# Zero matmuls among the first rows, split first loads, nine groups of rows and a last spread in other PSUM banks, in an attention-pooling kernel on eight cores

## Chip, cores, metric

One Trainium2 chip, 8 cores. The time is the device time of the slowest core in microseconds (us). Each core works on 64 of the 512 batch rows and no core talks to another.

## What is computed

```python
att_input = concatenate([x, cand, x * cand], axis=-1)   # x [512, 200, 128], cand [512, 128]
h = att_input @ W1 + b1                                 # W1 [384, 128]
h = where(h >= 0, h, a * h)
scores = (h @ W2 + b2)[..., 0]
scores = where(mask, scores, -inf)
weights = softmax(scores, axis=-1)                      # over 200 tokens
y = einsum('bt,btd->bd', weights, x)                    # [512, 128]
```

## The kernel before

For one row the hidden layer is one matrix: `w_eff = w1a + w1c * cand` (W1 is split in w1a, w1b, w1c), and `w1b . cand + b1` is a bias. `x` lies with its 128 features on the partitions. The rows are taken in three units: a pair (2 rows, one PSUM bank of hidden values), a quad (4 rows, one for each quadrant of 32 partitions), a group (one or two quads whose scores are kept together). There are 6 groups of 8 rows (0 to 5) and 4 of 4 rows (6 to 9).

All orders are written out by hand, one program per engine:

- **TensorE** (lines 412 to 532): `hidden_pair` (L422, two records per row because of float32) multiplies `w_eff` with `x`; `x_dots` (L444) and `relu_dots` (L454) add up the scores of a group in `s_bank` (the last group in `last_scores`, a bank of hidden values); `spread_weights` (L476) copies the softmax weights of each row to 128 partitions into `w_banks`. In the loop a group is: two quads hidden, x_dots(k), relu_dots(k), spread_weights(k-1). Ahead of it stand 6 matmuls of zeros (L494) and `constants()` (L486, L488). At the end one matmul (L531) adds up the totals.
- **VectorE** (L306, L318, L326): `build_row` makes `w_eff` of 12 quads, of which 8 read w1a from PSUM (`w1a_ps`, in the fourth bank of `w_banks`) and 4 from SBUF; `mask_and_max(k)` takes the maximum of a group's scores and frees `s_bank` for x_dots(k+1); `weighted_sums(k, g)` multiplies the spread weights with `x` and frees a bank of `w_banks` for the next spread. At the end reciprocal (L402) and product (L405).
- **ScalarE** (L241, L250, L260): `relus` of each pair, the mask, the exponentials `exps_of(k)`.
- **GpSimd** (L184, L188, L193, L200 to L210): `w_eff` of 4 quads, the masks, and `cut(k)`, which splits the exponentials of groups 0 to 5 in three bfloat16 parts that their spread reads.
- **Loads**: SyncE issues `first` (w1a, w1c, cand) and eight chunks of `x` (L169, L173), ScalarE's queue `second` and `mask` (L264, L265).

The spread of group 0 overwrites `w1a_ps`, so TensorE waits there for all builds that read it:

```python
if r == 0 and k >= 1:
    pe.wait_ge(weights_used, sums_done(k - 1, g))
if r == 0 and k == 0 and g == QUAD - 1:
    pe.wait_ge(built, len(PSUM_QUADS) * QUAD)
```

Of the kernel before, what the change touches and what calls it, by code (L numbers as in the profile page):

```python
# [7 lines left out]
ROWS = BATCH // CORES  # L8
P = 128
# [4 lines left out]
FULL_GROUPS, SHORT_GROUPS = 6, 4  # L14
GROUPS = FULL_GROUPS + SHORT_GROUPS
GROUP_QUADS = [PLACES] * FULL_GROUPS + [1] * SHORT_GROUPS
FULL_ROWS = FULL_GROUPS * PLACES * QUAD
GROUP_START = [sum(GROUP_QUADS[:k]) for k in range(GROUPS)]
CUT_GROUPS = FULL_GROUPS
# [3 lines left out]
X_CHUNKS = [2, 2, 4, 4, 8, 12, 16, 16]  # L23
X_STARTS = [sum(X_CHUNKS[:i]) for i in range(len(X_CHUNKS))]
PAIR = 2
# [3 lines left out]
WARM_UPS = 6  # L29


POOL_QUADS = [3, 6, 9, 12]
DVE_QUADS = [q for q in range(QUADS) if q not in POOL_QUADS]
SBUF_ROWS = 2
PSUM_QUADS = [0, 1, 2, 4, 5, 7, 8, 10]
MASK_AFTER = 2
# [5 lines left out]
FIRST = {"w1a": H, "w1c": H, "cand": ROWS}  # L42
SECOND = {"w1b": H, "w2_row": H, "b1": 1, "w2": 1, "a": 1, "b2": 1,
          "place": PLACES, "place_of_column": PLACES * USED, "less_high": 1, "less_middle": 1,
          "row_at": PLACES * QUAD}
# [12 lines left out]
SECOND_AT, SECOND_COLS = columns(SECOND)  # L58


def build(nc, x_in, first_in, second_in, mask_in, out):
# [3 lines left out]
    with ExitStack() as ctx:  # L65
# [8 lines left out]
        w_eff = sb("w_eff", [P, ROWS, H])  # L74
        first = sb("first", [P, FIRST_COLS])
        second = sb("second", [P, SECOND_COLS])
        mask = sb("mask", [P, GROUPS, TOKENS], u8)
# [5 lines left out]
        const_weights = sb("const_weights", [P, PLACES, USED])  # L83
# [25 lines left out]
        bias_ps, const_ps, w1a_ps = w_banks[:, 0, 0:ROWS], w_banks[:, 1, 0:GROUPS], w_banks[:, QUAD - 1, 0:H]  # L109
        last_scores = h_bank[PAIRS % H_BANKS]  # L110
        totals_ps = h_bank[(PAIRS - 2) % H_BANKS][:, 0:ROWS]

        def of(name):
            return first[:, FIRST_AT[name]] if name in FIRST_AT else second[:, SECOND_AT[name]]
# [12 lines left out]

        def row_of(k, r, g):
            return (GROUP_START[k] + r) * QUAD + g

        def places_of(k, g):

            return w_banks[:, g, 0:GROUP_QUADS[k] * TOKENS].rearrange("p (r t) -> p r t", t=TOKENS)

# [13 lines left out]
        first_loaded, second_loaded, mask_loaded = sem("first_loaded"), sem("second_loaded"), sem("mask_loaded")  # L148
        zeros_set, scores_cleared = sem("zeros_set"), sem("scores_cleared")
        w1a_copied, bias_summed, bias_ready = sem("w1a_copied"), sem("bias_summed"), sem("bias_ready")  # L150
        wx_ready = sem("wx_ready")
        x_weights_ready, w2_scaled, w2_placed = sem("x_weights_ready"), sem("w2_scaled"), sem("w2_placed")
        const_summed, const_ready, ones_set = sem("const_summed"), sem("const_ready"), sem("ones_set")
# [13 lines left out]
        @block.sync  # L167
        def _(sp):
            sp.dma_start(first[:, :], first_in).then_inc(first_loaded, 16)  # L169
            for i, n in enumerate(X_CHUNKS):  # L170
                rows = slice(X_STARTS[i], X_STARTS[i] + n)
                at = slice(X_STARTS[i] * P * TOKENS, (X_STARTS[i] + n) * P * TOKENS)
                sp.dma_start(x[:, rows, :], x_in[at].rearrange("(p n t) -> p n t", p=P, t=TOKENS)  # L173
                             ).then_inc(x_loaded[i], 16)
            sp.wait_ge(y_ready, 1)
            sp.dma_start(out, y[:, :]).then_inc(stored, 16)
            sp.wait_ge(stored, 16)
# [3 lines left out]
        def _(pool):  # L181
            def build_w(quad):
# [6 lines left out]
                                        of("w1a").unsqueeze(1).to_broadcast([P, QUAD, H]),  # L189
# [24 lines left out]
            nc.gpsimd.memset(x_weights[:, :, :], 0.0).then_inc(zeros_set, 1)  # L214
# [12 lines left out]
            build_w(12)  # L227
            cut(2)
            cut(3)
            masks(slice(7, GROUPS))  # L230
# [5 lines left out]
        def _(act):  # L236
# [9 lines left out]
            def mask_for(k):  # L246
                act.wait_ge(mask_scaled, 1 if k < 2 else 2 if k < 4 else 3 if k < 7 else 4)
                if k == 0:
                    act.wait_ge(const_ready, 1)
# [13 lines left out]

            act.dma_start(second[:, :], second_in).then_inc(second_loaded, 16)  # L264
            act.dma_start(mask[:, :, :], mask_in).then_inc(mask_loaded, 16)  # L265
            act.wait_ge(first_loaded, 16)
            nc.scalar.copy(w1a_ps, of("w1a")).then_inc(w1a_copied, 1)  # L267
            act.wait_ge(second_loaded, 16)
            nc.scalar.activation(w2_lin[:, :], of("w2"), ACT.Copy, scale=of("a")).then_inc(w2_scaled, 1)
            act.wait_ge(bias_summed, 1)  # L270
            nc.scalar.activation(bias[:, :], bias_ps, ACT.Identity, bias=of("b1")).then_inc(bias_ready, 1)
# [3 lines left out]
            act.wait_ge(bias_ready, 1)  # L275
            relus(0)
            nc.scalar.activation(const_weights[:, :, :].rearrange("p r u -> p (r u)"), of("place_of_column"), ACT.Copy,
                                 scale=w2_lin[:, :]).then_inc(w2_placed, 1)
# [3 lines left out]
            relus(1)  # L282
            relus(2)
            nc.scalar.activation(ones_at[:, :, :], of("place").unsqueeze(2).to_broadcast([P, PLACES, P]), ACT.Copy
                                 ).then_inc(ones_set, 1)
            for pair in range(3, PAIRS):
                relus(pair)
                quad = pair // QUAD_PAIRS
                if pair % QUAD_PAIRS == QUAD_PAIRS - 1:
                    if MASK_AFTER <= quad < MASK_AFTER + GROUPS:  # L290
                        mask_for(quad - MASK_AFTER)
                    if quad == MASK_AFTER + GROUPS:
                        nc.scalar.activation(whole_ones_at[:, :, :],
                                             of("place").unsqueeze(2).to_broadcast([P, PLACES, P]),
                                             ACT.Copy).then_inc(ones_set, 1)
                if quad <= 12 and pair % QUAD_PAIRS == QUAD_PAIRS - 1 and quad % 2 == 0 and quad >= 2:
                    exps_of(quad // 2 - 1)
                elif pair in (27, 29, 31):
                    exps_of({27: 6, 29: 7, 31: 8}[pair])
            exps_of(GROUPS - 1)  # L300
# [3 lines left out]
        def _(dve):  # L304
            def build_row(row, w1a):
                nc.vector.scalar_tensor_tensor(w_eff[:, row, :], of("w1c"), of("cand")[:, row:row + 1], w1a,  # L306
                                               ALU.mult, ALU.add).then_inc(built, 1)

            def build_w(quad):
                for row in range(quad * QUAD, (quad + 1) * QUAD):  # L310
                    build_row(row, w1a_ps if quad in PSUM_QUADS else of("w1a"))
# [10 lines left out]
            def weighted_sums(k, g):  # L322
                dve.wait_ge(spread, spread_done(k, GROUP_QUADS[k] - 1, g))
                for r in range(GROUP_QUADS[k]):
                    row = row_of(k, r, g)
                    done = nc.vector.tensor_tensor_reduce(  # L326
                        product[:, r * QUAD + g, :], places_of(k, g)[:, r, :], x[:, row, :], scale=1.0, scalar=0.0,
# [3 lines left out]
            nc.vector.memset(const_ps, 0.0)  # L331
            nc.vector.memset(s_bank[:, 0:TOKENS], 0.0).then_inc(scores_cleared, 1)
            nc.vector.memset(all_ones[:, :], 1.0)
            dve.wait_ge(first_loaded, 16)
            for row in range(SBUF_ROWS):
                build_row(row, of("w1a"))
# [5 lines left out]
            for i, part in enumerate(("w1a", "w1c")):  # L342
                nc.vector.tensor_tensor_reduce(product[:, i, 0:H], of(part), of("w2_row"), scale=of("a"), scalar=0.0,
# [4 lines left out]

            def x_weights_of(into, cands):
                return nc.vector.tensor_scalar(into, cands.unsqueeze(3).to_broadcast([*cands.shape, PARTS]),  # L350
                                               wx[:, 1:2], wx[:, 0:1], ALU.mult, ALU.add)

# [6 lines left out]
            build_w(2)  # L359
            build_w(4)  # L360
            dve.wait_ge(const_summed, 1)
            nc.vector.tensor_scalar(row_const[:, :], const_ps, of("b2"), None, ALU.add).then_inc(const_ready, 1)
            build_w(5)
# [8 lines left out]
            mask_and_max(5)  # L372
            weighted_sums(4, 0)
            weighted_sums(4, 1)
            weighted_sums(4, 2)
            mask_and_max(6)
            weighted_sums(4, 3)
            weighted_sums(5, 0)
            weighted_sums(5, 1)
            mask_and_max(7)  # L380
            weighted_sums(5, 2)
            weighted_sums(5, 3)
            totals_full = totals_at[:, 0:FULL_ROWS].rearrange("p (k s) -> p k s", s=PLACES * QUAD)
            nc.vector.tensor_tensor(totals_full, totals[:, 0:FULL_GROUPS].unsqueeze(2).to_broadcast(totals_full.shape),
                                    of("row_at").unsqueeze(1).to_broadcast(totals_full.shape), ALU.mult)
# [5 lines left out]
            mask_and_max(9)  # L391
            for g in range(QUAD):
                weighted_sums(8, g)
            dve.wait_ge(exp_ready, GROUPS)
            totals_short = short(totals_at)
            nc.vector.tensor_tensor(totals_short, totals[:, FULL_GROUPS:].unsqueeze(2).to_broadcast(totals_short.shape),
# [191 lines left out]
```

## Time and profile before

| | us |
|---|---|
| three runs | 61.73, 61.66, 61.52 (median 61.66) |
| the profiled execution | 61.05 |
| its span on the slowest core (core 3) | 59.0 |
| spans of the eight cores | 57.2 to 59.0 |
| busy on core 3: TensorE / VectorE / ScalarE / GpSimd | 50.2 / 41.3 / 34.0 / 25.5 |

The span runs from a core's first to its last instruction. Between span and time of the profiled execution lie 2.05 us. Rows below are `start us, us, engine line op out<-in xcount [idle before <-what ended it]`.

### The profile page before, as it was taken

The page shows a single profiled execution, that of the slowest core. Times are in us where ns is not written, and L with a number is a line of the kernel's source. Part 1 is how long each engine was busy: PE and PEld are TensorE (multiplying, and loading weights), DVE is VectorE, ACT ScalarE, POOL GpSimd, SP SyncE. Part 2 cuts the span into 40 slices and gives each one's busy share as a digit, 9 for nine tenths or more (in the row PEclk, how much of TensorE's full clock was granted, in tenths as well). Part 3 has the DMA queues.
Part 4 walks back from the last instruction along what each step waited for, and adds up shares of the span by engine and source line. Part 5 has one row for each costly group of instructions (what it writes and reads, how often), then busy time and mean ns, then how long its engine had stood idle before and what let it go on. Part 6 is the DMA issues. An engine that isn't in the chain of part 4 may idle for free.

```text
span 59.0 us, 1466 instructions; the slowest of 8 cores (57.2 to 59.0 us)
## 1 busy us (share of the span) xinstructions
PE 50.2 (85%) x498; PEld 34.5 (58%) x498; DVE 41.3 (70%) x211; ACT 34.0 (58%) x103; POOL 25.5 (43%) x42
## 2 busy tenths in 40 slices
PE   1970859999999999999979999997999779997910
PEld 0310838969579569669629958763555454555600
DVE  3003999807159769999978998995960894689760
ACT  0803045576939969959956739996369465433000
POOL 6001954970007899899974850580580000000000
PEclk9999999999999999999999999999999999998555
DMA  0499799999999999850000000000000000000001
GB/s 0 46 265 226 230 265 299 328 341 319 299 334 304 364 347 312 315 231 23 11 0 0 0 0 0 0 11 0 0 0 0 0 6 0 11 0 0 0 0 22
DMA packets 1735, 7.24 MB, mean 123 GB/s; under 512 B 320, under 2 KB 960, under 8 KB 1344
## 3 DMA queue, kind: packets, MB, share of 16 engines
q1 hardware_dynamic: 1440, 6.75, 37.2%
q10 hardware_dynamic: 288, 0.40, 2.4%
q8 instruction: 4, 0.07, 0.4%
q14 instruction: 3, 0.02, 0.1%
HBM read 7.12 MB, written 0.03 MB: 121 GB/s over the span
## 4 chain that ended last, share of the span: by engine, by line
PE 45%; POOL 20%; DMA 12%; DVE 11%; issue 4%; ACT 2%; SPq 1%; ACTq 0%; DVEq 0%; POOLq 0%
PE h_bank L422 25%; DMA x<-x_in 12%; PE w_banks L476 6%; PE s_bank L444 5%; PE s_bank L454 5%; DVE product L326 4%; POOL w_eff L188 4%; POOL w_eff L184 4%; POOL parts L210 3%; POOL less L203 3%; DVE w_eff L306 3%; POOL middle L205 3%; DVE neg_score L318 2%; POOL high L200 2%; ACT exps L260 2%
## 5 line engine op out<-in xcount | busy, mean ns | idle before, releaser
L422 PE MATMUL h_bank<-x,w_eff 128*128 128x200 f32 x128 | 28.5, 372 | 2.9 <-DMA x<-x_in 2.8
L422 PEld LDWEIGHTS h_bank<-x,w_eff 128*128 128x128 f32 x128 | 23.3, 207 | 7.4 <-issue 4.1
L241 ACT ACTIVATE relu<-h_bank,bias 128x200 f32<-128x200 f32 x64 | 22.8, 431 | 7.6 <-PE h_bank L422 7.4
L326 DVE CUSTOM_DVE_ANT_0 product<-w_banks,x 128x200 f32<-128x200 f32 x64 | 19.2, 360 | 4.2 <-PE w_banks L476 4.2
L306 DVE SCALAR_TENSOR_TENSOR w_eff<-first 128x128 f32<-128x128 f32 x18 | 8.2, 512 | 4.0 <-DMA first<-first_in 4.0
L306 DVE SCALAR_TENSOR_TENSOR w_eff<-first,w_banks 128x128 f32<-128x128 f32 x30 | 8.1, 340 | 0.0
L444 PE MATMUL s_bank<-x,x_weights 128*6 128x200 f32 x120 | 6.8, 334 | 1.1 <-DVE neg_max L318 1.1
L200 POOL TENSOR_SCALAR high<-exps,second 128x200 f32<-128x200 bf16 x6 | 2.6, 432 | 10.4 <-ACT exps L260 10.4
L260 ACT ACTIVATE exps<-neg_score,neg_max 128x200 f32<-128x200 f32 x10 | 4.6, 464 | 4.1 <-DVE neg_max L318 4.1
L454 PE MATMUL s_bank<-relu,relu_weights 128*6 128x200 f32 x120 | 6.7, 333 | 0.0
L318 DVE CUSTOM_DVE_ANT_0 neg_score<-s_bank,mask_add 128x200 f32<-128x200 f32 x9 | 3.3, 364 | 4.4 <-PE s_bank L454 2.8
L184 POOL TENSOR_TENSOR w_eff<-first 128x512 f32<-128x512 f32 x4 | 4.2, 1061 | 4.2 <-ACT w_banks L267 4.1
L250 ACT ACTIVATE mask_add<-mask_add,row_const 128x200 f32<-128x200 f32 x10 | 4.7, 474 | 2.0 <-POOL mask_add L193 2.0
L326 DVE DVE_READ_ACCUMULATOR2_ANT weighted<- 128x1 f32 x64 | 5.3, 82 | 0.0
L188 POOL TENSOR_TENSOR w_eff<-w_eff,first 128x512 f32<-128x512 f32 x4 | 5.1, 1268 | 0.3
L444 PEld LDWEIGHTS s_bank<-x,x_weights 128*6 128x6 f32 x120 | 2.3, 86 | 4.0 <-DVE neg_max L318 1.9
L476 PE MATMUL w_banks<-exps,whole_ones_at 2*128 2x200 f32 x32 | 4.2, 429 | 0.4 <-ACT exps L260 0.3
L454 PEld LDWEIGHTS s_bank<-relu,relu_weights 128*6 128x6 f32 x120 | 2.9, 88 | 2.2 <-issue 0.7
L203 POOL TENSOR_TENSOR less<-exps,high 128x200 f32<-128x200 f32 x6 | 3.7, 614 | 0.5
L210 POOL TENSOR_TENSOR parts<-less,middle 128x200 f32<-128x200 f32 x6 | 3.7, 612 | 0.5
L494 PE MATMUL h_bank<-zeros 128*128 128x512 bf16 x6 | 2.7, 630 | 1.3 <-POOL zeros L213 1.3
L476 PEld LDWEIGHTS w_banks<-exps,whole_ones_at 2*128 2x128 f32 x32 | 2.8, 204 | 1.6 <-issue 1.6
(46 smaller groups left out, 26.3 us busy)
## 6 DMA issues: line engine op xcount, KB each, us to landing
x<-x_in SPq DMA_DIRECT2D x2, 1600.0 KB, 21.5
x<-x_in SPq DMA_DIRECT2D x1, 1200.0 KB, 15.4
x<-x_in SPq DMA_DIRECT2D x2, 400.0 KB, 8.4
x<-x_in SPq DMA_DIRECT2D x1, 800.0 KB, 10.7
x<-x_in SPq DMA_DIRECT2D x2, 200.0 KB, 5.9
mask<-mask_in ACTq DMA_DIRECT2D x1, 250.0 KB, 6.2
first<-first_in SPq DMA_DIRECT2D x1, 160.0 KB, 4.6
second<-second_in ACTq DMA_DIRECT2D x1, 142.0 KB, 4.8
```

The lines of the kernel that those rows point to most:

```text
L184: nc.gpsimd.tensor_tensor(w_eff[:, rows, :], of("w1c").unsqueeze(1).to_broadcast([P, QUAD, H]), of("cand")[:, rows].unsqueeze(2).to_broadc ...
L188: nc.gpsimd.tensor_tensor(w_eff[:, rows, :], w_eff[:, rows, :], of("w1a").unsqueeze(1).to_broadcast([P, QUAD, H]), ALU.add).then_inc(pool_ ...
L203: nc.gpsimd.tensor_tensor(less[:, :], whole, high[:, :], ALU.add).then_inc(less_ready, 1)
L210: nc.gpsimd.tensor_tensor(kept, less[:, :], middle[:, :], ALU.add).then_inc(parts_ready, 1)
L241: done = nc.scalar.activation(relu[:, row, :], h_bank[pair % H_BANKS][:, i * TOKENS:(i + 1) * TOKENS], ACT.Relu, bias=bias[:, row:row + 1])
L260: nc.scalar.activation(exps[:, k % 2, :], neg_score[:, k % 2, :], ACT.Exp, scale=-1.0, bias=neg_max[:, k % 2:k % 2 + 1], accum_out=totals[ ...
L306: nc.vector.scalar_tensor_tensor(w_eff[:, row, :], of("w1c"), of("cand")[:, row:row + 1], w1a, ALU.mult, ALU.add).then_inc(built, 1)
L326: done = nc.vector.tensor_tensor_reduce(product[:, r * QUAD + g, :], places_of(k, g)[:, r, :], x[:, row, :], scale=1.0, scalar=0.0, op0=AL ...
L422: done = nc.tensor.matmul(h_bank[pair % H_BANKS][:, i * TOKENS:(i + 1) * TOKENS], w_eff[:, row, :], x[:, row, :], start=True, stop=True)
L444: nc.tensor.matmul(scores(k, g), x_weights[:, row, :], x[:, row, :], start=(r == 0), stop=False)
L454: done = nc.tensor.matmul(scores(k, g), relu_weights[:, r, :], relu[:, row_of(k, r, g), :], start=False, stop=(r == n - 1))
L476: nc.tensor.matmul(w_banks[:, g, r * TOKENS:(r + 1) * TOKENS], ones[at, r, :], weights[at], start=True, stop=True).then_inc(spread, 1)
```

## The change

- 9 matmuls of zeros ahead of the first pair (6 before) and 5 between the first and the second pair, all into `h_bank[1]`.
- w1a has a load of its own, `second` is cut in two (`second`, `third`), the mask in two (groups 0 and 1 first; the rest behind the sixth chunk of `x` on SyncE's queue), `x` comes in ten chunks.
- Groups: seven of 8 rows and two of 4. Only groups 0 to 5 are cut; group 6 (8 rows) is spread in float32.
- GpSimd builds 6 quads instead of 4, VectorE 10 instead of 12, all of these 10 with w1a in PSUM (but for the first two rows). VectorE makes the last five of them in one piece ahead of mask_and_max(1), and the spread of group 0 waits for all 40 rows.
- The constants come from one matmul with ones and three steps of VectorE instead of 24 small matmuls and one step. bias is summed behind the second pair. The dots of group 0 are done quad by quad.
- At the end TensorE does quads 13 and 14 in one go. The last spread goes to `h_bank[0..2]` and `s_bank` and so waits for no weighted sum. The totals are summed in two parts, the first (groups 0 to 4) within spread 5; the reciprocal of that part stands ahead of `weighted_sums(5, 3)`.

```diff
-FULL_GROUPS, SHORT_GROUPS = 6, 4
-GROUP_QUADS = [PLACES] * FULL_GROUPS + [1] * SHORT_GROUPS
-X_CHUNKS = [2, 2, 4, 4, 8, 12, 16, 16]
-WARM_UPS = 6
-POOL_QUADS = [3, 6, 9, 12]
+GROUP_QUADS = [2, 2, 2, 2, 2, 2, 2, 1, 1]
+CUT_GROUPS = 6
+X_CHUNKS = [2, 2, 4, 4, 4, 4, 8, 8, 12, 16]
+MASK_WITH = 5
+EARLY_MASKS = 2
+WARM_UPS = 9
+FILLS = 5
+POOL_QUADS = [2, 5, 7, 10, 12, 14]
+TOTALS_GROUPS = 5
...
+        last_banks = [h_bank[0], h_bank[1], h_bank[2], s_bank]
...
(GpSimd)
-            build_w(3)
+            build_w(2)
             pool.wait_ge(x_weights_ready, 1)
-            pool.wait_ge(mask_loaded, 16)
-            masks(slice(0, 2))
-            build_w(6)
-            masks(slice(2, 4))
+            pool.wait_ge(masks_loaded, 16)
+            masks(slice(0, EARLY_MASKS))
+            build_w(5)
+            build_w(7)
             cut(0)
-            build_w(9)
+            pool.wait_ge(late_masks_loaded, 16)
+            masks(slice(EARLY_MASKS, 5))
+            build_w(10)
             cut(1)
-            masks(slice(4, 7))
             build_w(12)
             cut(2)
+            build_w(14)
             cut(3)
...
(ScalarE)
+            act.wait_ge(third_loaded, 16)
+            act.wait_ge(bias_summed, 1)
+            nc.scalar.activation(bias[:, :], bias_ps, ACT.Identity, bias=of("b1")).then_inc(bias_ready, 1)
+            act.wait_ge(bias_ready, 1)
+            relus(0)
+            nc.scalar.activation(lin_bias[:, :], bias[:, :], ACT.Copy, scale=w2_lin[:, :]).then_inc(lin_bias_ready, 1)
+            for pair in range(1, 5):
+                relus(pair)
+            mask_for(0)
+            relus(5)
...
+            for k in range(FULL_GROUPS - 1):
+                exps_of(k)
+                relus(4 * k + 6)
+                mask_for(k + 1)
+                relus(4 * k + 7)
+                relus(4 * k + 8)
...
+                relus(4 * k + 9)
+            mask_for(7)
+            exps_of(6)
+            relus(30)
+            mask_for(8)
+            relus(31)
+            exps_of(7)
+            exps_of(8)
...
(VectorE)
+            build_w(6)
             mask_and_max(0)
-            for quad in (7, 8, 10):
+            for quad in (8, 9, 11, 13, 15):
                 build_w(quad)
-            for k, quad in ((1, 11), (2, 13), (3, 14), (4, 15)):
+            for k in range(1, 6):
                 mask_and_max(k)
                 for g in range(QUAD):
                     weighted_sums(k - 1, g)
-                build_w(quad)
...
+            place_totals(0, TOTALS_GROUPS, 0, TOTALS_ROWS).then_inc(totals_placed, 1)
             mask_and_max(6)
+            for g in range(QUAD - 1):
+                weighted_sums(5, g)
             mask_and_max(7)
             dve.wait_ge(totals_spread, 1)
+            nc.vector.reciprocal(inv_total[:, 0:TOTALS_ROWS], totals_ps)
+            weighted_sums(5, QUAD - 1)
             for g in range(QUAD):
                 weighted_sums(6, g)
             mask_and_max(8)
...
(TensorE)
-                        if r == 0 and k >= 1:
+                        if r == 0 and 1 <= k < GROUPS - 1:
                             pe.wait_ge(weights_used, sums_done(k - 1, g))
-                            pe.wait_ge(built, len(PSUM_QUADS) * QUAD)
+                            pe.wait_ge(built, len(DVE_QUADS) * QUAD)
...
+            fill(WARM_UPS)
             hidden_pair(0)
+            fill(FILLS)
+            hidden_pair(1)
+            pe.wait_ge(third_loaded, 16)
             nc.tensor.matmul(bias_ps, of("w1b"), of("cand"), start=True, stop=True).then_inc(bias_summed, 1)
-            hidden_pair(1)
+            x_dots(0, range(0, 1))
             hidden(1)
             constants()
+            relu_dots(0, range(0, 1))
             hidden(2)
+            x_dots(0, range(1, 2))
+            relu_dots(0, range(1, 2))
...
+            hidden(13)
+            hidden(14)
             x_dots(6)
+            spread_weights(5, (totals_ps, slice(0, TOTALS_ROWS)))
             relu_dots(6)
+            hidden_pair(30)
             x_dots(7)
             relu_dots(7)
+            spread_weights(6)
+            hidden_pair(31)
             x_dots(8)
             relu_dots(8)
             spread_weights(7)
+            pe.wait_ge(max_ready, GROUPS)
             spread_weights(8)
```

## Rows read from the trace of the kernel before

**Rows 1.** The page of core 3: span, 40 slices of TensorE and its granted clock.

```profile
span 59.0 us, 1466 instructions; the slowest of 8 cores (57.2 to 59.0 us)
...
PE   1970859999999999999979999997999779997910
...
PEclk9999999999999999999999999999999999998555
```

**Rows 2.** Span and mean granted clock of three cores.

```profile
core 0: 57.2 us, clock 0.956
...
core 3: 59.0 us, clock 0.960
...
core 6: 58.1 us, clock 0.951
```

**Rows 3.** Timeline of core 3, TensorE, zeros to the end of group 0.

```profile
1.31 2.74 PE L494 MATMUL h_bank<-zeros 128*128 128x512 bf16 x6 [1.31 <-POOL zeros L213]
...
8.84 4.42 PE L422 MATMUL h_bank<-x,w_eff 128*128 128x200 f32 x12 [0.73 <-DMA x<-x_in]
...
16.62 2.97 PE L422 MATMUL h_bank<-x,w_eff 128*128 128x200 f32 x16
```

**Rows 4.** Timeline of core 0, TensorE: the first pair after the zeros.

```profile
6.10 0.92 PE L422 MATMUL h_bank<-x,w_eff 128*128 128x200 f32 x4 [2.04 <-DMA x<-x_in]
```

**Rows 5.** Core 0 in stretches: us, TensorE busy, granted clock, DMA share, GB/s.

```profile
6.00:8.80 2.80, 1.70 (x8) 0.81 0.90 232
8.80:11.00 2.20, 2.20 (x9) 0.50 0.98 298
```

**Rows 6.** Timeline of core 6, TensorE: first and next pairs.

```profile
7.98 1.67 PE L422 MATMUL h_bank<-x,w_eff 128*128 128x200 f32 x4 [3.93 <-DMA x<-x_in]
...
9.76 3.06 PE L422 MATMUL h_bank<-x,w_eff 128*128 128x200 f32 x12
```

**Rows 7.** DMA issues of the page: count, KB each, us to landing.

```profile
first<-first_in SPq DMA_DIRECT2D x1, 160.0 KB, 4.6
second<-second_in ACTq DMA_DIRECT2D x1, 142.0 KB, 4.8
```

**Rows 8.** Timeline of core 3, ScalarE, VectorE and GpSimd around mask_and_max(0).

```profile
14.58 1.42 ACT L241 ACTIVATE relu<-h_bank,bias 128x200 f32<-128x200 f32 x4 [0.54 <-PE h_bank L422]
...
16.87 0.37 DVE L318 CUSTOM_DVE_ANT_0 neg_score<-s_bank,mask_add 128x200 f32<-128x200 f32 x1 [1.90 <-PE s_bank L454]
...
17.16 2.93 DVE L306 SCALAR_TENSOR_TENSOR w_eff<-first,w_banks 128x128 f32<-128x128 f32 x11
...
17.93 0.43 POOL L200 TENSOR_SCALAR high<-exps,second 128x200 f32<-128x200 bf16 x1 [4.96 <-ACT exps L260]
```

**Rows 9.** Timeline of core 3, TensorE: four of the spreads of cut groups.

```profile
21.00 0.36 PE L476 MATMUL w_banks<-parts,ones_at 6*128 6x200 bf16 x8
...
25.67 0.35 PE L476 MATMUL w_banks<-parts,ones_at 6*128 6x200 bf16 x8
...
30.83 0.35 PE L476 MATMUL w_banks<-parts,ones_at 6*128 6x200 bf16 x8 [0.43 <-POOL parts L210]
...
40.48 0.36 PE L476 MATMUL w_banks<-parts,ones_at 6*128 6x200 bf16 x8
```

**Rows 10.** Timeline of core 3, the end.

```profile
47.59 0.53 PE L444 MATMUL s_bank<-x,x_weights 128*6 128x200 f32 x8 [0.78 <-DVE neg_max L318]
...
48.92 0.62 PE L476 MATMUL w_banks<-exps,whole_ones_at 2*128 2x200 f32 x8
...
54.10 1.54 PE L476 MATMUL w_banks<-exps,whole_ones_at 2*128 2x200 f32 x8 [0.32 <-ACT exps L260]
...
55.58 0.69 PE L531 MATMUL h_bank<-totals_at,all_ones 128*128 128x64 f32 x2
...
56.30 0.56 DVE L402 RECIPROCAL inv_total<-h_bank 128x64 f32<-128x64 f32 x1
56.90 0.23 DVE L405 TENSOR_TENSOR y<-weighted,inv_total 128x64 f32<-128x64 f32 x1
```

More of the change, by code:

```diff
@@ L58, with build @@
 SECOND_AT, SECOND_COLS = columns(SECOND)
-def build(nc, x_in, first_in, second_in, mask_in, out):
+THIRD_AT, THIRD_COLS = columns(THIRD)
+def build(nc, x_in, w1a_in, first_in, second_in, third_in, mask_in, out):
     f32, bf16, u8 = mybir.dt.float32, mybir.dt.bfloat16, mybir.dt.uint8
@@ L310, in build_w @@
                 for row in range(quad * QUAD, (quad + 1) * QUAD):
-                    build_row(row, w1a_ps if quad in PSUM_QUADS else of("w1a"))
+                    build_row(row, w1a_ps)
             def mask_and_max(k):
@@ L341, in _ @@
             dve.wait_ge(second_loaded, 16)
[L342 to L343 removed]
+            for i, part in enumerate((w1a[:, :], of("w1c"))):
+                nc.vector.tensor_tensor_reduce(product[:, i, 0:H], part, of("w2_row"), scale=of("a"), scalar=0.0,
                                                op0=ALU.mult, op1=ALU.add, accum_out=wx[:, i:i + 1]
@@ L455, in relu_dots, with spread_totals, spread_weights @@
                                                 start=False, stop=(r == n - 1))
-                done.then_inc(scores_ready, 1)
-            def spread_weights(k):
+                if places[-1] == n - 1:
+                    done.then_inc(scores_ready, 1)
+            def spread_totals(into, rows):
+                nc.tensor.matmul(into, all_ones[:, :], totals_at[:, rows], start=True, stop=True
+                                 ).then_inc(totals_spread, 1)
+            def spread_weights(k, totals=None):
                 if k == 0:
                     pe.wait_ge(ones_set, 1)
-                    pe.wait_ge(const_ready, 1)
+                    pe.wait_ge(const_ready, 2)
                 if k < CUT_GROUPS:
@@ L475, in spread_weights @@
                         at = slice(QUADRANT * g, QUADRANT * g + used)
-                        nc.tensor.matmul(w_banks[:, g, r * TOKENS:(r + 1) * TOKENS], ones[at, r, :], weights[at],
-                                         start=True, stop=True).then_inc(spread, 1)
+                        nc.tensor.matmul(spread_at(k, g, r), ones[at, r, :], weights[at], start=True, stop=True
+                                         ).then_inc(spread, 1)
             def constants():
-                pe.wait_ge(bias_ready, 1)
@@ L481, in constants @@
-                pe.wait_ge(w2_placed, 1)
-                pe.wait_ge(scores_cleared, 1)
-                for g in range(QUAD):
-                    at = slice(QUADRANT * g, QUADRANT * g + USED)
-                    for r in range(PLACES):
-                        nc.tensor.matmul(const_ps[at, 0:FULL_GROUPS], const_weights[:, r, :],
-                                         full(bias)[:, :, r, g], start=(r == 0), stop=(r == PLACES - 1))
-                    done = nc.tensor.matmul(const_ps[at, FULL_GROUPS:GROUPS], const_weights[:, 0, :],
-                                            short(bias)[:, :, g], start=True, stop=True)
@@ L490, in constants, with fill @@
-                done.then_inc(const_summed, 1)
+                pe.wait_ge(ones_filled, 1)
+                pe.wait_ge(lin_bias_ready, 1)
+                nc.tensor.matmul(const_ps, all_ones[:, :], lin_bias[:, :], start=True, stop=True
+                                 ).then_inc(const_summed, 1)
+            def fill(n):
+                for i in range(n):
+                    nc.tensor.matmul(h_bank[1][:, :], zeros[:, 0:P], zeros[:, 0:512], start=True, stop=True)
             pe.wait_ge(zeros_set, 1)
-            for i in range(WARM_UPS):
-                nc.tensor.matmul(h_bank[0][:, :], zeros[:, 0:P], zeros[:, 0:512], start=True, stop=True)
@@ L504, in _ @@
-            relu_dots(0)
-            for k in range(1, FULL_GROUPS):
+            x_dots(0, range(1, 2))
+            relu_dots(0, range(1, 2))
+            for k in range(1, 6):
                 hidden(2 * k + 1)
@@ L562 @@
                   b2=np.broadcast_to(np.asarray(L0_rec_b2).reshape(1, 1), (P, 1)))
-    second = np.concatenate([second[name] for name in SECOND], axis=1)
+    second = np.concatenate([fields[name] for name in SECOND], axis=1)
+    third = np.concatenate([fields[name] for name in THIRD], axis=1)
     in_maps = []
```

218 lines of the change are left out of this document (102 added, 116 removed).

## Prediction, made before the changed kernel was run

> **What bounds the kernel now.** I read the page first: TensorE is the engine with work in nearly every slice from the fourth on, and the granted clock is down only in the last slices [rows 1]. Then the view of all cores: they do the same work, yet lie 1.8 us apart [rows 2]. Their timelines tell why. On core 3 the six matmuls of zeros take 0.43 us each once started, the low level of 1.2 GHz (512 columns). The twelve records of the second to fourth pair take 4.42 us, 0.37 each, and sixteen later ones 2.97, 0.186 each [rows 3]. So up to about 13.3 us core 3 runs at the low level, though the clock column says 1.00 there: it shows only changes. On core 0 the first pair, four records, takes 0.92 us, which is the high level; then the engine waits for `x`, and the granted clock is 0.81 and 0.50 in the next stretches [rows 4, 5]. The zeros raised it, the gap ahead of the data lost it again. On core 6 the data come late: first pair at 7.98 us, in 1.67 us, low level [rows 6]. I call M0 the start of mask_and_max(0). It is 16.87 us on core 3 [rows 8]; on core 0 and core 6 it is about 1.3 and 0.4 earlier, by where their first sixteen dense records end.
>
> From M0 on TensorE paces the loop: spread to spread takes 4.67 us (21.00 to 25.67), once 5.16 with 0.43 us of waiting for GpSimd's parts [rows 9]. At the end (from 41 us) short chains alternate: dots, maximum, exponential, spread, sum, with TensorE waiting 0.78 us for a maximum, and the last spread paced by the sums that free its banks: 1.54 us against 0.62 of an unhindered one [rows 10].
>
> **The start.** Nine zeros take 3.8 us at the low level (9 x 0.427) and end at 5.15 us, inside the present wait for data: free. Five more take 2.1 us at the low level, 1.07 at the high one. On core 3 the first pair starts at 6.1 us and the second finds its data at 8.84 [rows 3]; with the pair at the high level (0.75) the fills end at 7.9, so they are hidden. On core 6 the second pair comes right behind the bias [rows 6], so there they cost up to 1.1 us.
>
> First loads: on SyncE's queue 498 KB instead of 560 stand up to the second chunk, on ScalarE's 64 KB of w1a come first. At the 232 GB/s of that stretch [rows 5] 62 KB are 0.27 us, and all 166 KB less on both queues are 0.7. I take 0.4 for the data of the second pair; ends 0 and 0.7. The rows of the issues hardly depend on size: 160 KB landed in 4.6 us and 142 KB in 4.8 [rows 7]. The Trainium skill, page "DMA: Bandwidth & Descriptors", section "Bandwidth", advises batches of 1 MiB or more and calls transfers under 64 KB dominated by descriptors. By that rule the smaller pieces bring nothing, and the 0.4 us would be 0; the sum then ends 0.4 us later.
>
> What is late next is ScalarE. The bias now waits for the second pair. On core 3: data 8.45, pair 0.73, bias matmul 0.3, done at 9.5. Then ScalarE has bias 0.3, twelve relus at 0.345 (a quarter of 1.42 less overlap [rows 8]) = 4.15, lin_bias 0.2, the mask 0.4, waits 0.2: 14.75. TensorE needs for its part (hidden 1 and 2 with 2.9, dots of group 0 before the last 1.1, constants 0.35) only 4.4, so it waits for relus(5), then 0.35 of dots: M0 = 15.1, against 16.87: 1.75 us earlier. On a core with late data like core 6: first pair at 7.6, 0.75, fills 1.07, second pair 0.73, bias 0.3: 10.45, so M0 = 16.05, against about 16.44: 0.4 earlier. VectorE's new steps (product with row_at, two reductions) are not in the trace; nearest rows are the 0.23 of L405 and the 0.56 of L402 each [rows 10], 0.7 to 1.7 us together, and VectorE has 1.90 us idle ahead of M0 [rows 8]: nothing, unless the constants come late (then at most 0.5).
>
> **The middle.** VectorE now builds 20 rows in one piece behind mask_and_max(0): eleven took 2.93 us [rows 8], so 20 take 5.33; with the maximum they end at M0 + 5.75. TensorE reaches the fourth matmul of spread 0 at M0 + 4.4 (as before: 21.1 - 16.87 is 4.2). It stands for about 1.35 us with all its queue behind it. This is the main cost of the change. Behind it four periods of 4.67 follow: spread 4 ends at M0 + 24.65, before at 40.77 - 16.87 = 23.9. So the middle is 0.75 us longer; it loses 1.35 and gets back the 0.43 wait and a late build of `w_eff`. GpSimd: cut, masks and one build per group are, from the row at M0 + 1.05 [rows 8], to the end of cut(2) 12.9 us as before (17.93 to 30.83 holds the same five pieces [rows 8, 9]): parts 2 at M0 + 13.95, wanted at M0 + 15.1. Its two extra builds are hidden, with 1.1 us to spare; without that stop of TensorE they would be on the path.
>
> **The end.** From the end of spread 4 I lay the new order out with durations of the rows (quad 1.45, dots of 8 rows 0.75 a kind, of 4 rows 0.4, sum 0.286 a row, maximum 0.35, exponential 0.45). Quads 13 and 14: 2.9; x_dots(6) 3.7; spread 5 with totals (the 64-column matmul took 0.69 at the low clock, so 0.35 at the high one) 4.4; relu_dots(6) 5.1; pair 30 and group 7's dots 6.65. VectorE: maximum 6 at 5.55, six sums 7.3, maximum 7 at 7.6, the reciprocal of 40 columns (0.56 for 64 [rows 10]; bounds 0.23 and 0.56, taken 0.4) 8.0, two sums 8.6. Spread 6's fourth bank waits for these, TensorE stands for 1.35 us, spread 6 ends 9.35. Pair 31 10.05, relus 10.9, dots 11.4; sums of group 6 end 11.3; maximum 8 11.85; sums 7 13.0, placing totals 0.35, sums 8 14.5 (their spread, free of its banks, was done at 13.0), reciprocal 0.3, product 0.25: 15.15. Before: 57.13 - 40.77 = 16.35 on core 3 with the low clock at the end, about 15.9 on cores 0 and 6. So 1.2 us shorter, 0.75 on a core that was at the high level.
>
> **Sum.** From M0 to y is 24.65 + 15.15 = 39.8 us, as long as it was on cores 0 and 6 and 0.45 shorter than on core 3. What is gained is the start. Core 3: 15.1 + 39.8 + 1.9 for the store = 56.8. A core like core 6: 16.05 + 39.8 + 1.85 = 57.7. The slowest counts: about 57.5, with 2.05 outside 59.55, against 61.05. The median of the runs was 0.6 above the profiled one; so about **60.1**, 2.5% below.
>
> **Rivals.** (1) *The clock stays low through the fills.* Then on the late core pair 0 takes 1.5 instead of 0.75, the fills 2.1 instead of 1.07, pair 1 and bias 0.95 more: M0 is 2.75 us later, 62.9. It decides from where the fills end behind the arrival of the second chunk. For it: core 6 was low at 7.98 in spite of the zeros [rows 6]. Against: nine zeros are busy 1.1 us longer and six were enough on core 0 [rows 4]. This is the case that ends slower. (2) *The clock falls in the end* during the 1.35 us stop ahead of spread 6. Pair 31, dots, spread and totals at the low level cost 0.7 + 0.4 + 0.25, so 61.4, faster or the same. For it: core 3 lost it at about 52 us with less idle time. The Trainium skill, page "TensorE: Matmul & The Clock Gate", section "HAM oscillation", ties such losses to the engine's idle gaps; it names the same step as this rival. (3) *The change doesn't do what it says:* the start gains nothing since constants, x_weights or the third load hold group 0 up; then only the fluctuation of the slowest core is gained: 61.5. (4) *More is gained:* data come 0.7 us earlier or more on the late cores, or the stop at spread 0 is half as long: 59.1.
>
> **Numbers.** Forecast 0.45, (1) 0.12, (2) 0.15, (3) 0.08, (4) 0.20. A measurement of this kernel tells about 0.3% from no change. Faster: 0.45 + 0.20 + 0.10 of (2) + 0.03 of (3) = 0.78; same 0.05 + 0.05 = 0.10; slower 0.12. The range leaves out (1) and the far edge of (4): 58.7 to 61.7.
>
> **What would show it.** Right: the first records after the second fill at 0.19 us on all cores; M0 at 15 to 16; TensorE idle about 1.3 us in front of spread 0 with a build of VectorE as its end; 4.67 us between later spreads without waits; about 1.3 us idle in spread 6. Wrong: x4 of pair 1 in 1.5 us, no wait at spread 0, waits for parts of GpSimd, or a clock of 0.5 before 50 us.

## The result, and the profile after

| | before | after |
|---|---|---|
| median of 4 runs, us | 61.59 | 64.97 |
| range, us | 61.31 to 61.73 | 64.42 to 65.65 |
| profiled execution, us | 61.05 | 64.78 |
| spans of the cores, us | 57.2 to 59.0 | 57.2 to 62.7 |

The ratio is 1.0499, interval 1.0412 to 1.0586: 5% slower, where 60.1 us had been forecast and 61.7 was the upper end. In all six executions of the changed kernel on this chip some cores had a mean granted clock of 0.83 to 0.88, and the ratio is taken from the two in which all eight cores had. The profiled execution shows what stands behind such a mean: a granted clock of 0.81 on cores 4 to 7 from about 24.5 us on, while the cores 0 to 3 show no such level. Three of the four times of the kernel before are those of the table ahead of the prediction, so the two kernels were timed side by side only in part, and which chip the result was measured on is not on record.

The page of the changed kernel (core 7), which answers to [rows 1]; the 8 in the clock's row is new:

```profile
span 62.7 us, 1444 instructions; the slowest of 8 cores (57.2 to 62.7 us)
...
PE   1999399999992999999999999999999979995200
...
PEclk9999999999999999888888888888888886568755
```

The view of all cores says where it is, answering to [rows 2]:

```profile
core 0: 58.1 us, clock 0.979
core 1: 57.2 us, clock 0.936
core 2: 58.5 us, clock 0.953
core 3: 60.3 us, clock 0.903
core 4: 61.4 us, clock 0.851
core 5: 61.6 us, clock 0.850
core 6: 61.5 us, clock 0.845
core 7: 62.7 us, clock 0.852
```

Core 4 in stretches of some us (columns as in [rows 5]), then in quarters of a us. A stretch that holds a step shows the mean of both levels, so the 0.92 puts the step at about 24.9 us on core 4; read in the same way it comes between 24.5 and 24.7 on the three others of its die. (The 0.81 of core 0 in [rows 5] is no such level but a mean: in halves of a us that core shows 1.00 up to 7.5 us, then 0.76 and 0.50.)

```profile
20.00:25.00 5.00, 4.91 (x61) 1.00 1.04 324
25.00:30.00 5.00, 5.00 (x56) 0.81 0.24 95
...
24.50:24.75 0.25, 0.25 (x10) 1.00 0.39 154
24.75:25.00 0.25, 0.25 (x12) 0.92 1.22 410
25.00:25.25 0.25, 0.25 (x9) 0.81 0.75 307
```

What the sum had forecast for start and middle can be read on both kinds of cores. Core 7, TensorE to the second spread, then VectorE's M0 and its twenty rows:

```profile
1.32 3.69 PE L530 MATMUL h_bank<-zeros 128*128 128x512 bf16 x9 [1.32 <-POOL zeros L237]
4.84 0.84 PE L457 MATMUL h_bank<-x,w_eff 128*128 128x200 f32 x4
5.52 1.24 PE L530 MATMUL h_bank<-zeros 128*128 128x512 bf16 x5
7.92 0.92 PE L457 MATMUL h_bank<-x,w_eff 128*128 128x200 f32 x4 [1.15 <-DMA x<-x_in]
...
20.00 0.34 PE L519 MATMUL w_banks<-parts,ones_at 6*128 6x200 bf16 x5 [1.21 <-DVE w_eff L339]
...
24.65 0.39 PE L519 MATMUL w_banks<-parts,ones_at 6*128 6x200 bf16 x8
30.23 0.38 PE L519 MATMUL w_banks<-parts,ones_at 6*128 6x200 bf16 x8
```
```profile
14.40 0.37 DVE L351 CUSTOM_DVE_ANT_0 neg_score<-s_bank,mask_add 128x200 f32<-128x200 f32 x1 [1.24 <-PE s_bank L489]
...
14.69 5.25 DVE L339 SCALAR_TENSOR_TENSOR w_eff<-first,w_banks 128x128 f32<-128x128 f32 x20
```

The first pair is at the high level (0.84 for four records), M0 is at 14.40, the stop ahead of spread 0 is 1.21 us. Then the distance from spread to spread is 5.58 us (24.65 to 30.23). On core 0, at clock 1.00, it stays 4.66:

```profile
26.22 0.36 PE L519 MATMUL w_banks<-parts,ones_at 6*128 6x200 bf16 x8
30.88 0.36 PE L519 MATMUL w_banks<-parts,ones_at 6*128 6x200 bf16 x8
```

From M0 to y core 0 needs 40.2 us (15.96 to 56.20), core 7 45.3 (14.40 to 59.74). Of these 5.1 us 3.7 are lost up to the maximum of group 7, all of them at 0.81; VectorE's rows of it, core 0, then core 7:

```profile
48.06 0.36 DVE L351 CUSTOM_DVE_ANT_0 neg_score<-s_bank,mask_add 128x200 f32<-128x200 f32 x1
```
```profile
50.21 0.36 DVE L351 CUSTOM_DVE_ANT_0 neg_score<-s_bank,mask_add 128x200 f32<-128x200 f32 x1
```

The other 1.4 are lost behind it, where core 7 goes on at 0.81 and falls to 0.50 at about 52.3 us, while core 0 keeps 1.00 to beyond 54 us. TensorE's last pair, core 0, then core 7:

```profile
50.19 0.95 PE L457 MATMUL h_bank<-x,w_eff 128*128 128x200 f32 x4
```
```profile
52.57 1.70 PE L457 MATMUL h_bank<-x,w_eff 128*128 128x200 f32 x4
```

Forecast (60.1) and result (64.97) lie 4.9 us apart.

The Trainium skill, page "TensorE: Matmul & The Clock Gate", part 1, describes this third state: a peak-current limit that takes the matmul clock of a die to 13/16 (0.8125) once three of its cores run dense matmuls, and that all-zero operands do not trip. The 0.81 agrees. An estimate from its figure: a period of 4.66 us would become 5.74; 5.58 were measured. The page speaks of the whole die, and the runs differ there: of the six executions one had the low mean on cores 4 and 5 alone (62.3 us each, the six others 56.7 to 58.1), one on all cores but 0 and 1, one on all but 4 and 5.

### The profile page after: what moved, and what is told of

The parts are those of the page before. It is cut to its first block, busy times and chain, and to the rows that moved or that the text cites. A ratio compares the mean times of both kernels' runs of the same rounds, so it can differ in the third digit from the quotient of the medians.

```text
span 62.7 us, 1444 instructions; the slowest of 8 cores (57.2 to 62.7 us)
## 1 busy us (share of the span) xinstructions
PE 53.6 (85%) x486; PEld 35.9 (57%) x486; DVE 36.4 (58%) x204; ACT 33.3 (53%) x100; POOL 29.4 (47%) x45
## 4 chain that ended last, share of the span: by engine, by line
PE 64%; DVE 17%; DMA 10%; issue 2%; SPq 1%; ACT 1%; DVEq 0%; ACTq 0%
PE h_bank L457 38%; DMA x<-x_in 10%; PE s_bank L479 9%; DVE w_eff L339 8%; PE s_bank L489 8%; PE w_banks L519 6%; DVE product L359 6%; PE h_bank L489 1%; ACT relu L267 1%; SPq L195 1%; PE w_banks L495 1%; SPq L191 1%; DVE neg_score L351 1%; DVE inv_total L424 1%; DVE totals_at L370 0%
## 5 line engine op out<-in xcount | busy, mean ns | idle before, releaser
L457 PEld LDWEIGHTS h_bank<-x,w_eff 128*128 128x128 f32 x128 | 24.0, 211 | 4.9 <-issue 4.0
L359 DVE CUSTOM_DVE_ANT_0 product<-w_banks,x 128x200 f32<-128x200 f32 x60 | 17.8, 360 | 1.0 <-PE w_banks L519 0.8
L339 DVE SCALAR_TENSOR_TENSOR w_eff<-first,w_banks 128x128 f32<-128x128 f32 x38 | 10.2, 342 | 0.1
L212 POOL TENSOR_TENSOR w_eff<-w_eff,w1a 128x512 f32<-128x512 f32 x6 | 7.6, 1272 | 0.5
L208 POOL TENSOR_TENSOR w_eff<-first 128x512 f32<-128x512 f32 x6 | 6.2, 1041 | 2.9 <-ACT w_banks L295 2.7
L489 PE MATMUL s_bank<-relu,relu_weights 128*6 128x200 f32 x120 | 7.4, 360 | 0.0
L530 PE MATMUL h_bank<-zeros 128*128 128x512 bf16 x14 | 4.9, 514 | 1.3 <-POOL zeros L237 1.3
L519 PE MATMUL w_banks<-parts,ones_at 6*128 6x200 bf16 x48 | 2.8, 268 | 1.2 <-DVE w_eff L339 1.2
L530 PEld LDWEIGHTS h_bank<-zeros 128*128 128x128 bf16 x14 | 1.7, 126 | 3.7 <-issue 1.9
L217 POOL TENSOR_SCALAR mask_add<-mask 128x400 f32<-128x400 uint8 (+2 forms) x3 | 2.1, 693 | 3.1 <-DMA mask<-mask_in 2.9
```

The lines of the kernel that those rows point to most:

```text
L208: nc.gpsimd.tensor_tensor(w_eff[:, rows, :], of("w1c").unsqueeze(1).to_broadcast([P, QUAD, H]), of("cand")[:, rows].unsqueeze(2).to_broadc ...
L212: nc.gpsimd.tensor_tensor(w_eff[:, rows, :], w_eff[:, rows, :], w1a[:, :].unsqueeze(1).to_broadcast([P, QUAD, H]), ALU.add).then_inc(pool_ ...
L359: done = nc.vector.tensor_tensor_reduce(product[:, (r + (k == GROUPS - 1)) * QUAD + g, :], spread_at(k, g, r), x[:, row, :], scale=1.0, sc ...
L457: done = nc.tensor.matmul(h_bank[pair % H_BANKS][:, i * TOKENS:(i + 1) * TOKENS], w_eff[:, row, :], x[:, row, :], start=True, stop=True)
L489: done = nc.tensor.matmul(scores(k, g), relu_weights[:, r, :], relu[:, row_of(k, r, g), :], start=False, stop=(r == n - 1))
L519: nc.tensor.matmul(spread_at(k, g, r), ones[at, r, :], weights[at], start=True, stop=True).then_inc(spread, 1)
```

## Experiments

Five chips took part in what follows; each set of runs has the kernel before beside it.

**The changed kernel again**, on four chips (again, again2, again3, again4).

> The changed kernel once more, as the reference of this chip. The loss of the result is TensorE's clock: 0.81 granted from about 24.5 us on all four cores of a die at once. Theory A (the zeros ahead of and between the first pairs bring it), theory B (the rest of the change brings it): 0.81 on at least one die, 64 to 65.5 us. Theory C (it belongs to the chip and the moment, not to the change): no 0.81 here and 60 to 61 us.

> The changed kernel once more, as the reference of this set. Theory D (the 0.81 clock of a whole die is drawn by the dense float32 matmuls of its cores and depends on the chip or the moment; where it does not come, the change is worth what the sum says): either 60.0 to 61.0 us with no 0.81, or 64 to 65.5 us with 0.81 from about 24.5 us on all cores of a die, nothing between. Theory E (the change itself is slower and the 0.81 is a side effect): above the kernel before in either case.

> The changed kernel as the reference of a third set. Theory D (the 0.81 clock belongs to the chip or the moment; without it the change is worth the sum): 60 to 61.5 us without 0.81, or 64 to 65.5 us with it, nothing between.

> The changed kernel on one more chip. The 0.81 clock has shown itself with twofold and threefold load on pairs of cores, and for the changed kernel in the result alone. Theory F (the chip and the moment decide at this load): 60.7 to 61.3 us without 0.81, or 64 to 65.5 us with it.

| | changed | before, same chip | ratio |
|---|---|---|---|
| again | 60.68 | 61.17 | 0.984 (0.977 to 0.992) |
| again2 | 61.05 | 60.83 | none given |
| again3 | 61.25 | 60.93 | 0.998 (0.989 to 1.007) |
| again4 | 60.94 | 61.05 | none given |

In their four profiled executions all cores show 1.00 from 20 to 46 us. In all 20 no core had a mean clock under 0.908, where the cores with the 0.81 had at most 0.88. So the loss of the result comes and goes with the chip or the moment, as theories C and F and the first half of D say. The theories A and B, on which part of the change brings the 0.81, could not be tested without it. The second half of theory D, that the change is then worth what the sum says, missed: the sum says 2.5%, the first chip shows 1.6, the third none, and on the two others the medians differ by 0.4% one way and 0.2% the other. Theory E, that the change itself is slower, is not excluded by again2 and again3 (0.2 and 0.3 us above the kernel before, less than the scatter); the rows show a gain and a loss in it. Over the eight cores of again M0 comes at 14.35 us on the mean, against 16.06 in the kernel before, and from M0 to y it takes 40.9 us against 40.0.

**How much load draws the 0.81.** dense does each matmul of the hidden layer three times, writing the same result; dense_zero the same with `x` all zero in memory (its output is zero); zero_x is the changed kernel with `x` zero.

```diff
-                for i in range(PAIR):
+                for i in list(range(PAIR)) * 3:
...
+        x_rows = np.zeros_like(x_rows)
```

> The changed kernel with every matmul of the hidden layer done three times (the same result written again): 46 us more of dense float32 work on real data. If the 0.81 is drawn by dense matmuls on all cores of a die, as the record of the changed kernel suggests, it appears here on at least one die, with about 115 to 125 us; if this chip never grants 0.81, the clock stays at 1.00 in the middle and the span is about 103 to 106 us.

> The same threefold hidden layer with x all zero in memory (the result is zero). If the limit is one of current: no 0.81 here where dense has it, 103 to 106 us. If it is one of busy time: the same clock and time as dense. If dense shows no 0.81 either, the two times agree within 1 us.

> The changed kernel with x all zero in memory; every instruction and byte count stays, the result is zero. If the 0.81 is drawn by the current of matmuls on real data: none here, even where the changed kernel of this set has it. If it follows the share of time in which TensorE is busy: 0.81 where the changed kernel has it. Where no kernel of this set shows 0.81, this run tells nothing of it; the times then agree within 0.5 us.

dense took 116.95 us, dense_zero 101.85 (1 us under its forecast), two executions each on one chip, on which the changed kernel itself (again3) had no 0.81. The stretches of core 4 of dense, then of dense_zero:

```profile
8.00:10.00 2.00, 2.00 (x13) 1.00 0.99 312
10.00:12.00 2.00, 2.00 (x18) 0.88 0.97 306
12.00:16.00 4.00, 4.00 (x21) 0.81 0.99 320
```
```profile
8.00:12.00 4.00, 4.00 (x30) 1.00 0.93 301
...
40.00:60.00 20.00, 20.00 (x177) 1.00 0.00 1
```

TensorE is busy all the time in both. Only the data differ, so the step depends on the data that the matmuls read and not on the share of time in which TensorE is busy. That the quantity behind it is the current no run measures. In dense all eight cores had it, from 9 to 12 us on and pair by pair: cores 2 and 3 at about 9.3 us, 4 to 7 between 10.3 and 10.7, 0 and 1 at about 11.8 (means of 0.808 to 0.829). zero_x (60.66 us) told nothing, since its neighbours had no 0.81 either.

**Do the zeros bring a die nearer to it?** Each hidden matmul twice (`* 2` for `* 3`), in the kernel before, in the changed one, and in the changed one with 6 and 0 zeros.

> The kernel before with every matmul of the hidden layer done twice (the same result written again), a load between the kernel itself (never 0.81 so far) and the threefold one (0.81 from about 11 us). Theory F (what decides is the load of the dense stretch, hardly how the first rows are filled): the same share of cores with 0.81 as the twofold changed kernel, from the same time within 2 us. Theory G (the zeros and the early high clock bring the die to its limit): here later, on fewer dies or not at all. Span 80 to 84 us without 0.81, 88 to 93 with it.

> The changed kernel with every matmul of the hidden layer done twice. Theory F: as twofold before. Theory G: 0.81 here from 10 to 15 us on both dies, on more cores or sooner than in the twofold kernel before. Span 79 to 83 us without 0.81, 88 to 93 with it.

> The twofold changed kernel with 6 zero matmuls at the start and none between the pairs. Theory G: as twofold before, 0.81 later or on fewer dies than in the twofold changed kernel. Theory F: as the twofold changed kernel.

Without the 0.81: 81.58, 79.55 and 80.43 us. With it 88 to 91. It came in 2 of 3 executions of twice_before, 3 of 4 of twice_after, 0 of 2 of twice_few. In four of these five executions it took two neighbouring cores: in twice_before 86.3 and 85.5 us on cores 0 and 1 beside 76.2 to 78.7 on the six others, in twice_after 88.6 and 87.1 on cores 6 and 7, 87.3 and 87.4 on 2 and 3, 87.8 and 87.5 on 0 and 1. In the fifth, of twice_before, it was the whole die of cores 4 to 7 (81.8, 85.9, 89.2 and 89.5 us, means of 0.87 to 0.829). So the kernel before, with six zeros, none between the pairs, and the old order, can have the 0.81 too, once the load is doubled. Two in three and three in four are too few to say that both are equally prone, and theory F's further claim, the same time within 2 us, can't be read: the profiled executions are ones without the 0.81. Two executions of twice_few don't settle the part of the zeros.

**The zeros by themselves.** few_zeros has WARM_UPS = 6, FILLS = 0; before_zeros is the kernel before with nine and five.

```diff
-WARM_UPS = 9
-FILLS = 5
+WARM_UPS = 6
+FILLS = 0
```
```diff
             hidden_pair(0)
+            for i in range(FILLS):
+                nc.tensor.matmul(h_bank[1][:, :], zeros[:, 0:P], zeros[:, 0:512], start=True, stop=True)
             pe.wait_ge(second_loaded, 16)
```

> The changed kernel with 6 zero matmuls at the start and none between the pairs, as before. Theory A: no 0.81, 60 to 61.5 us, some cores at the low level for the first rows. Theory B: 0.81 as in the changed kernel, 64 us or more.

> The changed kernel with 6 zeros at the start and none between the pairs. Where the changed kernel has 0.81 here: theory G (the zeros bring it) none in this run, 62 to 64 us; theory F as often as in the changed kernel, 65 to 67 us. Without 0.81 on this chip: 62.3 to 64.3 us as before, from the low clock of the first rows; that would say again what the zeros are worth, 2 to 3 us.

> The kernel before with nothing but the zeros: 9 at the start and 5 between the first two pairs. Theory A: 0.81 from about 25 us on at least one die, 64 us or more. Theory B: no 0.81; 60.5 to 61.5 us, since the cores whose clock was low up to 13 us gain up to 1.5 us.

few_zeros took 63.41 and 62.84 us, 2.7 and 1.9 more than the changed kernel beside it, with no 0.81 in the middle of the profiled executions. The first of these times lies between the forecasts of theories A and B, and is a miss of both; the second was forecast. Its core 1, TensorE, through the first group:

```profile
4.05 1.67 PE L457 MATMUL h_bank<-x,w_eff 128*128 128x200 f32 x4
7.60 1.67 PE L457 MATMUL h_bank<-x,w_eff 128*128 128x200 f32 x4 [1.87 <-DMA x<-x_in]
...
11.20 2.92 PE L457 MATMUL h_bank<-x,w_eff 128*128 128x200 f32 x8
```

Both pairs are at the low level, and so is most of quad 1 (eight records need 1.5 to 1.9 at the high one). Not all of the loss is in the first rows: M0 comes at 14.1 to 17.3 us on the cores of few_zeros (13.8 to 14.8 in again), and from M0 to y it takes up to 42.3 us (41.5 in again). In the changed order the zeros are worth 1.9 to 2.7 us. In the kernel before they gave 0.992 (0.985 to 0.998), with a median of 61.50 against 61.17: about nothing.

**Without the stop ahead of spread 0** (no_stop, no_stop2): quads 13 and 15 are built later, from SBUF.

```diff
-                    build_row(row, w1a_ps)
+                    build_row(row, w1a[:, :] if quad in (13, 15) else w1a_ps)
...
-            for quad in (8, 9, 11, 13, 15):
+            for quad in (8, 9, 11):
...
+                if k <= 2:
+                    build_w({1: 13, 2: 15}[k])
...
-                            pe.wait_ge(built, len(DVE_QUADS) * QUAD)
+                            pe.wait_ge(built, (len(DVE_QUADS) - 2) * QUAD)
```

> The changed kernel with quads 13 and 15 built from SBUF behind the weighted sums of groups 0 and 1, so that the spread of group 0 waits for 32 rows and not 40. The stop of 1.21 us ahead of it goes. If the four cores' common restart behind that stop trips the clock (a form of theory B), no 0.81 and 59 to 60 us; under theory A the 0.81 stays and the time is 63 to 65 us.

> The changed kernel without the stop ahead of the spread of group 0, repeated beside the others. If the 0.81 comes for the changed kernel here and the common restart behind the stop draws it: none here, 59.7 us. If the density of the work draws it: 0.81 here too, 63 to 64 us. If it does not come at all: about 59.7 us, 1.0 below the changed kernel.

59.72 and 59.86 us, 0.976 (0.972 to 0.981) and 0.985 (0.976 to 0.994) of before, and 1.0 to 1.2 under the changed kernel beside them. The rows give the stop less: on cores that keep the high clock to 52 us, M0 to y takes 39.6 us without it and 40.2 with it, 0.65 us. The stop itself was 1.21 us; some of it comes back as waits for GpSimd, which had been hidden behind it, 0.30 to 0.35 us in one period of every core and 0.2 in the next. Core 0 of no_stop2:

```profile
22.99 0.27 PE L521 MATMUL w_banks<-parts,ones_at 6*128 6x200 bf16 x4 [0.35 <-POOL parts L234]
```

**The clock of the end.** In the profiled execution of again the clock fell to 0.5 between 49 and 50.4 us on seven of eight cores. Core 0 kept it; core 4 lost it. TensorE's last pair and dots, core 0, then core 4:

```profile
49.03 0.94 PE L457 MATMUL h_bank<-x,w_eff 128*128 128x200 f32 x4
49.91 0.53 PE L479 MATMUL h_bank<-x,x_weights 128*6 128x200 f32 x8
```
```profile
48.82 1.44 PE L457 MATMUL h_bank<-x,w_eff 128*128 128x200 f32 x4
50.18 0.85 PE L479 MATMUL h_bank<-x,x_weights 128*6 128x200 f32 x8
```

From M0 to y core 0 needs 40.2 us (14.82 to 55.04) and core 4 41.5 (14.61 to 56.07), the six others 40.8 to 41.0. In again4, where core 1 fell earlier (0.83 in the stretch from 46 to 50 us), it is 42.3 us (15.03 to 57.29). end_zeros puts three zero matmuls into the stop ahead of spread 6:

```diff
             relu_dots(7)
+            fill(3)
             spread_weights(6)
```

> The changed kernel with three more matmuls of zeros ahead of spread 6, in the 1.35 us in which TensorE stands there. On seven of eight cores the granted clock fell to 0.5 at 49 to 51 us. Rival 2 (that stop costs the clock of the end, 1.2 us): the fall comes later or not at all, spans 0.5 to 1.0 us shorter than in the changed kernel of the same clock. Otherwise: the same fall at the same place, 0 to 0.2 us.

60.29 us against 61.05 beside it (59.36 to 61.35 against 59.75 to 61.63). In the profiled execution three cores kept the clock beyond 52 us, not one; five lost it at the same place. But M0 to y is 40.2 us on the three and 41.0 to 41.4 on the five, as in the changed kernel, and an execution of again4, without these zeros, has four cores with means over 0.98, as only cores that keep the clock have. So it is not shown that the zeros hold the clock.

**Together** (best2, best3): no_stop, end_zeros, and all sums of group 5 ahead of the maximum of group 7.

```diff
             for g in range(QUAD - 1):
                 weighted_sums(5, g)
-            mask_and_max(7)
             dve.wait_ge(totals_spread, 1)
...
             weighted_sums(5, QUAD - 1)
+            mask_and_max(7)
```

> The changed kernel with three repairs: no stop ahead of the spread of group 0, all sums of group 5 ahead of the maximum of group 7, three zero matmuls ahead of spread 6. The first is worth 1.0 us (measured 59.7 to 59.9), the order of the sums 0.2 to 0.4, the zeros 0 to 0.5 by the clock of the end: 59.0 to 59.6 us without 0.81; about 63 us with 0.81 on a die.

> The repaired kernel (no stop ahead of spread 0, sums of group 5 ahead of maximum 7, three zeros ahead of spread 6) repeated: 58.4 to 59.2 us without 0.81. It is denser than the changed kernel, so by theory F it has 0.81 wherever that has it, with 62.5 to 63.5 us.

Both 58.78 us (before: 61.23 and 61.05), ratio 0.956 (0.948 to 0.964) in the first: it beats the kernel before, and it lies 2 us under the medians of the changed one. M0 to y is 39.2 to 39.3 us on seven cores of best3, and 40.0 on core 0 (13.61 to 53.57), which lost its clock at about 49 us. The ten executions are not all alike. One of best2 took 61.13 us: on its core 0 the clock was low again in quad 1, and M0 came at 17.11. One of best3 took 64.99 us, with 59.6 to 62.9 on cores 4 to 7 and mean clocks of 0.859 to 0.806: by these means the 0.81 came back, on a kernel with the same start as the changed one. A variant with the reciprocal behind the sums (best) has no run: nothing in it keeps TensorE from writing a PSUM bank while VectorE reads it.

> The changed kernel with three repairs: no stop ahead of the spread of group 0, all sums of group 5 ahead of the maximum of group 7 and the reciprocal behind them, three zero matmuls ahead of spread 6. By the steps of the sum: 1.0 us from the first (measured at 59.7 to 59.9), 0.4 us from the earlier sums, 0 to 0.5 from the clock of the end: 59.0 to 59.5 us without 0.81.

## Why the prediction was wrong

**The step that failed** is in the sum: "from M0 to y is 24.65 + 15.15 = 39.8 us" was taken for all eight cores at the clock of the rows of before. I read the granted clock as having two levels and had no rival for a third. It measured 45.3 us on core 7, with 0.81 from 24.7 us on, and 45.0 to 45.3 on the cores 4 to 7. Rival 1, the one that was to end slower, is not what happened: in the profiled execution the second pair is at the high level on all eight cores. But it lives on single cores. Core 3 waited 1.26 us for a `w_eff` ahead of quad 1 and then did it at the low level (2.83 us for eight records), which put its M0 at 17.18; on core 7 of again2 first pair and fills were low just as rival 1 has it (1.67 and 2.34 us), and its M0 was 16.19.

**The start** was right in kind and on most cores too cautious in size: M0 13.8 to 14.8 us on the cores of again, 14.3 to 16.0 in the result but for core 3, where 15.1 and 16.05 had been forecast. The term that was mis-sized is the data. I had compared two loads on one core [rows 7] and read that size hardly matters; but `first` landed in 2.2 to 3.1 us with 96 KB, against 2.8 to 4.6 with 160, and the first pair started at 4.8 to 6.1 us, against 6.1 to 8.0. The second pair, for which 0.4 us had been taken with 0.7 as the upper end, started 0.5 us earlier on the mean of the eight cores in the result (8.2 against 8.7) and 1.1 in again (7.7). So the smaller pieces did bring something. The wait for ScalarE that was to hold TensorE ahead of the last dots does not show: on core 7 no row of TensorE has idle time from 7.92 us to the end of group 0.

**The middle** was right where the clock stayed at 1.00: stop of 1.35 us forecast, 1.21 measured, twenty rows 5.33 and 5.25, period 4.67 and 4.66, no wait for GpSimd as long as the stop stands, and waits of 0.30 and 0.20 when it is taken away.

**The end** was half a us short even at the high level: 15.15 forecast, 15.7 on core 0 of the changed kernel (40.50, where spread 4 is over, to 56.20). Spread 6 ended 0.35 us late and the last pair took 0.87 us instead of 0.70. So M0 to y is 40.2 us against the 39.8 of the forecast and of the kernel before, and rival 2, given 0.15, was the rule and not the exception: seven of eight cores of again lost the clock between 49.1 and 50.4 us, at a price of 0.6 to 1.2 us against the core that kept it (1.3 forecast), and up to 2.0 us on cores of again4. In the kernel before five of eight cores need 39.8 us, and the three that lose the clock first, between 52.6 and 54.3 us, 40.25. This is the second term that was mis-sized, and it eats about half of what the start gains; so the four repeats lie at 0.984 to about 1.00 of before and not at 0.975.

**Open**: why the 0.81 came in six executions out of six in the result and in none of 20 on four chips afterwards, while no execution of the kernel before shows it. The twofold kernels say that both orders can reach the limit; whether the changed order or its earlier high clock tipped the chip of the result is not shown, as no experiment was made while the changed kernel had the 0.81.

## What to carry to other kernels

When a change makes the float32 matmuls of all cores denser, give a lower clock a price in the forecast: with real data it stepped to 0.81 here on two to eight cores at once and cost 5 us of 60. Repeat a close comparison on several chips, and look at every core's clock. Fill matmuls have to be tried in the order in which they will stand: they were worth 1.9 to 2.7 us in the new order and about nothing in the old one. When a wait for "all builds" is moved ahead of a busy engine, count how long the builder needs in one piece, and look at what the stop was hiding; here a stop of 1.21 us was worth 0.65.

## What the runs showed of the hardware

- A third level of the granted clock, 0.81, beside 1.00 and 0.50. In the result it begins within 0.4 us on the four cores of a die (24.5 to 24.9 us), but it can also take two neighbouring cores alone (4 and 5; 0 and 1; 2 and 3; 6 and 7, by their means), and in dense it came pair by pair.
- It goes by data: 0.81 from 9 to 12 us on in dense, 1.00 through the dense stretch with `x` zero, same instructions, 116.95 against 101.85 us.
- At 0.81 a period of 4.66 us becomes 5.58, a factor of 1.20; TensorE is busy all through it (5.00 of 5.00 us).
- Load between the kernel and its threefold form gives both outcomes on one chip: 79.55 and 90.74 us for the same twofold kernel.
- The first loads of a core land sooner when they are smaller: 2.2 to 3.1 us for 96 KB against 2.8 to 4.6 for 160 KB, over the eight cores of the two profiles.
